# The f32 sums of T for each group's seven products: made by VectorE at the end of an item instead of by GpSimd

### Which function is being tuned?

```python
x = x + attn(layernorm(x))     # x: (8, 4096, 1024) f32
x = x + ffn(layernorm(x))

def attn(x):
    q = einsum('bsd,kd->bsk', x, Wq) + bq
    k = einsum('bsd,kd->bsk', x, Wk) + bk
    v = einsum('bsd,vd->bsv', x, Wv) + bv
    scores = einsum('bqk,bsk->bqs', q, k) / sqrt(1024)
    sign_mask = sign(scores) + (sign(scores) == 0)
    masked = where(causal, scores * sign_mask, -inf)      # |scores|
    weights = softmax(masked, axis=2)
    return einsum('bqs,bsv->bqv', weights, v) @ Wo.T + bo
```

### What does the change do?

The three kinds of operations that make a T job's sums in `ftmp` (two additions over T's bf16 halves, and the four steps of `combine_right`) are taken out of GpSimd's `sums` and issued by VectorE, in `sums_t`, at the end of its step for the same item; the first job comes ahead of VectorE's first low part. VectorE waits for the low part of the job before (`s_flo`, the buffer's last reader) and for the load of T (`s_tk`). The jobs of kind "F" stay on GpSimd.

```diff
@@ -1448,6 +1448,26 @@
                 e.scalar_tensor_tensor(o, o, b_li.ap()[:, s:s + 1], xrow(f).ap(),
                                        op0=OP.mult, op1=OP.add).then_inc(s_fin, 1)
 
+        def sums_t(n):
+            if n not in sums_at or jobs[sums_at[n]][0] != "T":
+                return
+            q = sums_at[n]
+            _, k, half, _, _, _ = jobs[q]
+            if q > 0:
+                e.wait_ge(s_flo, q)
+            e.wait_ge(s_tk[k % 2], 32 * (k // 2 + 1))
+            t = tk[k % 2][half]
+            e.tensor_tensor(bass.AP(ftmp, 0, [[4096, 128], [512, 3], [256, 2], [1, 256]]),
+                            bass.AP(t, 0, [[4096, 128], [256, 3], [2048, 2], [1, 256]]),
+                            bass.AP(t, 1024, [[4096, 128], [256, 3], [2048, 2], [1, 256]]),
+                            op=OP.add)
+            e.tensor_tensor(bass.AP(ftmp, 7 * 512, [[4096, 128], [256, 2], [1, 256]]),
+                            bass.AP(t, 768, [[4096, 128], [2048, 2], [1, 256]]),
+                            bass.AP(t, 768 + 1024, [[4096, 128], [2048, 2], [1, 256]]),
+                            op=OP.add)
+            e.drain()
+            combine_right(e, ftmp, 512).then_inc(s_fc, 1)
+
         def first_tokens(n):
             if n == NI - 15:
                 e.wait_ge(s_fs, 16 * NJ)
@@ -1470,7 +1490,9 @@
             update(n)
             if 0 < i <= 4 and not odd:
                 c_mixlow(e, 0, i - 1)
-
+            sums_t(n)
+
+        sums_t(-1)
         low(0)
         for p in range(NP):
             more = p + 1 < NP
@@ -1561,23 +1583,12 @@
         def sums(n):
             q = sums_at[n]
             kind, k, half, _, _, _ = jobs[q]
-            if kind == "F":
-                e.wait_ge(s_fl, 64 * (k + 1))
-                if k < 4:
-                    e.sem_inc(s_fc, 1)
-                    return
-            else:
-                e.wait_ge(s_tk[k % 2], 32 * (k // 2 + 1))
-                t = tk[k % 2][half]
-                e.tensor_tensor(bass.AP(ftmp, 0, [[4096, 128], [512, 3], [256, 2], [1, 256]]),
-                                bass.AP(t, 0, [[4096, 128], [256, 3], [2048, 2], [1, 256]]),
-                                bass.AP(t, 1024, [[4096, 128], [256, 3], [2048, 2], [1, 256]]),
-                                op=OP.add)
-                e.tensor_tensor(bass.AP(ftmp, 7 * 512, [[4096, 128], [256, 2], [1, 256]]),
-                                bass.AP(t, 768, [[4096, 128], [2048, 2], [1, 256]]),
-                                bass.AP(t, 768 + 1024, [[4096, 128], [2048, 2], [1, 256]]),
-                                op=OP.add)
-                e.drain()
+            if kind == "T":
+                return
+            e.wait_ge(s_fl, 64 * (k + 1))
+            if k < 4:
+                e.sem_inc(s_fc, 1)
+                return
             combine_right(e, ftmp, 512).then_inc(s_fc, 1)
 
         def lows(n):
```

### Where does the old version spend its time?

One profiled execution on the slowest core, in us unless ns is written; L12 is line 12 of the kernel. 1 busy time (PEld: TensorE's weight loads), 2 busy tenths in 40 slices (PEclk: granted clock), 3 DMA queues, 4 the chain that ended last, 5 costly groups with the idle time before them and its releaser, 6 DMA issues.

```text
span 3235.0 us, 48201 instructions; the slowest of 8 cores (3212.4 to 3235.0 us)
## 1 busy us (share of the span) xinstructions
PE 3147.2 (97%) x17626; PEld 1725.2 (53%) x17626; DVE 1683.4 (52%) x2472; ACT 1160.2 (36%) x1908; POOL 634.0 (20%) x339
## 2 busy tenths in 40 slices
PE   7999999999969999999999999999999999999999
PEld 3444444444546666666666666665444544444444
DVE  6577664111255646455554445344556536665664
ACT  3355554111223232323323332233565633333322
POOL 7410000122353505232332323000100000000000
PEclk9999999999989999999999999999999999999999
DMA  4335666354655365535726655431843363233231
GB/s 164 120 131 183 192 207 208 117 202 149 210 202 189 122 204 167 197 123 187 248 90 204 204 185 170 165 110 66 267 150 137 124 219 132 108 127 117 104 118 65
DMA packets 155686, 516.56 MB, mean 160 GB/s; under 512 B 13888, under 2 KB 14144, under 8 KB 150208
## 3 DMA queue, kind: packets, MB, share of 16 engines
q1 hardware_dynamic: 136832, 444.27, 41.6%
q0 software_dynamic: 18624, 69.21, 5.6%
HBM read 353.00 MB, written 160.43 MB: 159 GB/s over the span
## 4 chain that ended last, share of the span: by engine, by line
PE 76%; DMA 6%; DVE 6%; ACT 3%; DVEq 2%; issue 2%; POOL 2%; SPq 1%; POOLq 1%; ACTq 1%
PE ps L503 13%; PE ps L506 13%; PE ps L505 13%; PE ps L1307 5%; PE ps L1306 5%; PE ps L1305 5%; PE ps L1751 3%; PE ps L1750 3%; PE ps L1749 3%; DMA yk<-yops 3%; PE ps L1282 1%; ACT yt L723 1%; PE ps L164 1%; PE ps L166 1%; PE ps L165 1%
## 5 line engine op out<-in xcount | busy, mean ns | idle before, releaser
L1305 PE MATMUL ps<-uk,b_ph 128*128 128x512 bf16 x1056 | 401.8, 380 | 0.0
L1306 PE MATMUL ps<-uk,b_ph 128*128 128x512 bf16 x1056 | 401.6, 380 | 0.0
L1307 PE MATMUL ps<-uk,b_pl 128*128 128x512 bf16 x1056 | 401.5, 380 | 0.0
L1439 DVE SCALAR_TENSOR_TENSOR b_o<-b_o,b_al,ps 128x512 f32<-128x512 f32 x224 | 164.4, 743 | 141.2 <-PE ps L1307 140.4
L503 PE MATMUL ps<-yk,ts 128*128 128x256 bf16 x832 | 227.1, 273 | 0.0
L505 PE MATMUL ps<-yk,ts 128*128 128x256 bf16 x832 | 227.1, 273 | 0.0
L506 PE MATMUL ps<-yk,ts 128*128 128x256 bf16 x832 | 227.1, 273 | 0.0
L1368 DVE TENSOR_TENSOR b_a<-ps,b_sn 128x256 f32<-128x256 f32 x156 | 66.2, 424 | 285.8 <-PE ps L506 285.8
L631 PE MATMUL ps<-yt,mrow 128*128 128x512 bf16 x512 | 196.4, 384 | 5.2 <-DVE yt L695 5.2
L633 PE MATMUL ps<-yt,mrow 128*128 128x512 bf16 x512 | 196.5, 384 | 0.0
L632 PE MATMUL ps<-yt,mrow 128*128 128x512 bf16 x512 | 196.4, 384 | 0.0
(11 more groups left out here) (199 smaller groups left out, 6819.1 us busy)
## 6 DMA issues: line engine op xcount, KB each, us to landing
yk<-yops SPq DMA_DIRECT2D x180, 512.0 KB, 13.7
uk<-uops SPq DMA_DIRECT2D x120, 512.0 KB, 8.4
yops<-yt SPq DMA_DIRECT2D x32, 1024.0 KB, 8.9
yl<-yops SPq DMA_DIRECT2D x42, 512.0 KB, 9.9
xin<-x SPq DMA_DIRECT2D x32, 512.0 KB, 10.0
tops<-tout SPq DMA_DIRECT2D x32, 512.0 KB, 6.0
uops<-uout SPq DMA_DIRECT2D x16, 1024.0 KB, 4.8
tk<-tops SPq DMA_DIRECT2D x16, 1024.0 KB, 12.3
```

The source lines that it names most:

```text
L1305: e.matmul(out, ph[:, ks], uh, start=kc == 0, stop=False)
L1306: e.matmul(out, ph[:, ks], ul, start=False, stop=False)
L1307: t = e.matmul(out, pl[:, ks], uh, start=False, stop=kc == nk // 128 - 1)
```

### How long did it take before?

| | |
|---|---|
| median of 3 runs | 3265.76 us (3234.63 to 3504.95) |
| the profiled execution's own time | 3236.52 us |
| its span, slowest core | 3235.0 us (cores from 3212.4) |
| TensorE matmuls, busy | 3147.2 us, 97% |
| VectorE, busy | 1683.4 us, 52% |
| ScalarE, busy | 1160.2 us, 36% |
| GpSimd, busy | 634.0 us, 20% |
| mean granted TensorE clock, this core | 0.992 |

### What happened to the run time?

The kernel now needs 1.6% more time.

| kernel | time, us | against the kernel before |
|---|---|---|
| changed | 3303.2 (median of 4; 3289.42 the lowest) | ratio 1.0162, 95% interval 1.0107 to 1.0217 |
| changed, beside the kernel before on another chip | 3282.85 and 3293.74 | before there: 3240.25 to 3266.76 |

The change makes the kernel slower, by 1.6% in the first comparison and by 0.9% in the second (mean of two against mean of six). (Executions in which the cores of one die ran at a much lower clock are left out of the ratios, and of the second line.)

What follows compares the result with a forecast made beforehand. TensorE, busy 97% of the span, was taken as the bound. Six groups +12 us, first group about 5 back, two others 1 each: +5 us, from 3245 to 3250 us, 3222 to 3288 in 8 cases of 10.

Steps and rivals of the forecast that it cites:

- only 20 us could be won: Sums stage, 870 to 2000 us: TensorE waits 19.8 us for VectorE's low parts, 0.6% of the span; more can't be won.
- the first halves' sums, six items ahead of a group, are covered by TensorE's work: First half's job in each group: TensorE's scores and values cover VectorE's sums, 5.5 us a job, VectorE being 52% busy.
- the second halves' sums stand at the wrong place, just ahead of the maximum: Opening pair of a group: the second half's job adds 5.5 us on VectorE, the late engine there.
- 2 us of TensorE for each of six openings, +12: Group openings: 5.5 us added, less collision and xfin returns, counted as some 2 us more of TensorE in six groups.
- give back 1 us each: Two groups other than the first: each was to return 1 us of TensorE's time in the forecast sum.
- the sum: Whole kernel: +12 us for six groups, about 5 back from the first, 1 each from two others; +5 us.
- The collisions between VectorE and GpSimd: Group openings: less collision with GpSimd returns 1.5 to 2.5 us; the finishing operation takes 2.06 or 7.86 us.
- the first group gives about 5 us back: First group of the sums stage: it had the longest waits and gives back about 5 us.
- its xfin waits go: VectorE's wait for xfin, 15.6 us in 8 waits, goes with GpSimd's sums; 0.9 us returned at an opening.
- The way to the slower side: Strongest slower case: full second-half cost plus load wait, 7 x 5.5 + 10 - 5 = 44 us, 3289 us; slower by over 2%: 0.03.
- every second-half job reaching TensorE in full: Slower case, group openings: all seven second-half jobs cost TensorE their whole 5.5 us, 7 x 5.5.
- a wait for T's load ahead of the first sums: Slower case, stage start: first sums, ahead of the first low part, wait for T, loaded at 880.5 us; 10 us.

### Why was the prediction wrong?

The main cause of the measured slowdown: VectorE makes the sums of each group's second half just ahead of the maximum of the group's opening item, and TensorE waits for that maximum through the exponential, the high part and the low part. With the same sums on VectorE issued one step later, behind the pair's maxima, the attention stage took 1406.9 us instead of 1425.7 (1398.6 before) and the kernel 1.0023 of the time before instead of 1.0162.

- That TensorE's waits set the gain and the loss, and that only 20 us could be won: right as a bound of the gain. Those 20 us of waits became 38 to 41.
- That the first halves' sums, six items ahead of a group, are covered by TensorE's work: right. With only the second halves' sums back on GpSimd, TensorE waited 7.1 us for low parts at the six openings behind the first group, hardly more than before (6.6), and with only the first halves' sums back 24 (22.6 in the changed kernel).
- That the second halves' sums stand at the wrong place, just ahead of the maximum: right, and the step that failed was its size. The prediction counted 2 us of TensorE for each of six openings, +12. Measured on core 0 were 2.9 us more of wait each (3.9 against 1.1 before, 17.1 in six) and some 1.6 us of lost clock each (9.5 in six), +26.6. Nor did the two openings that had waited over 2 us before give back 1 us each, as the sum had it: they wait 3.9 us now, as the others do.
    - The clock was not in the sum at all. The granted clock fell to 0.97 or 0.93 over 50 us at every opening, where before the change it had done so at one of six. That adds some 9.5 us to the 17.1 of the waits.
    - The collisions between VectorE and GpSimd had the wrong sign. The prediction took 1.5 to 2.5 us off for them, since GpSimd has less to do. The finishing operation ahead of the maximum got only 0.4 us shorter (3.90 against 4.27 us), and GpSimd's bias addition, no longer held up behind the sums, now ran beside VectorE's: the four steps took 4.81 us instead of 2.83. With all bias additions left out, which takes 2.0 us off the sums and 2.3 us off the finishing operation, the six waits were gone. How long they would be without the sums' collision alone was not measured. The Trainium skill ("SBUF — State Buffer", Who interferes with whom) has it that a VectorE instruction with two inputs in SBUF and a GpSimd instruction that reads SBUF exclude one another, the second standing still until the first is through. The rows agree: the low part (L1412) and the update of the output (L1439), with one input in PSUM, keep their 0.69 and 0.75 us, and steps with both inputs in SBUF stretch, as from 2.83 to 4.81 us here.
- That the first group gives about 5 us back, as its xfin waits go: wrong. It cost 6.1 us more on core 0, 3.8 as the median of the eight. The first job stands ahead of the first low part; its four steps took 10.72 us beside GpSimd's last operations of the stage before. The xfin waits did go (from 22.5 to 6.2 us on core 0), but VectorE took the time for the sums. With the first job alone back on GpSimd the first group was 4.1 us shorter again.
- The way to the slower side, every second-half job reaching TensorE in full and a wait for T's load ahead of the first sums, 44 us and 3289 us, had the first mechanism right. The load's wait didn't come: the first sums started at 870.01 us, right behind the last copy of the stage before. The 880.5 us that the prediction took for the load was when GpSimd, coming straight from a bias addition, got to its first sums. That 3289 us is so close to the fastest run, 3289.42, is luck: the stage lost 27 us and not 44, and the rest went with the lower clock on a pair of cores. As for its chance, the trace before showed VectorE idle only 0.61 us ahead of the maximum at the fourth opening, so little of the 5.5 us could be hidden on VectorE itself.
- The rest, up to the 3303.2 us that were measured, goes with the lower clock on pairs of cores (0.81 in one stretch of core 4, ahead of the stage). It is in no sum, and whether the change has a part in it is not settled. On another chip the changed kernel was 30 us slower than the one before, close to the stage's 27.

### What carries over to other kernels?

Work moved to an engine with spare time costs what the chain behind its place costs, not its share of the span: look at what the engine does next, who waits for that, and how late it may be (here some 2.6 us, an estimate from one opening). Put such work behind the operation that others wait for; issuing it one step later took away 19 of 27 us. And when two engines hinder each other, work taken from one lets its next operation start earlier, and that one may meet the moved work.

### What was not expected of the hardware?

- Each wait of 3.9 us at a group's opening on core 0 was followed by a stretch at the lower clock: some 1.6 us lost for 2.9 us of added wait. In the kernel with the sums one step later, whose waits there are 1.5 to 2.1 us, the granted clock of the same openings is 1.00 in all six windows. Before the change two waits were as long as 2.2 and 2.3 us; behind one the clock fell (0.97), behind the other it did not (1.00).
- VectorE's four steps of 512 columns took 2.83 us alone, 4.81 us beside a bias addition of GpSimd and 10.72 us beside two of these and the last operation of the stage before.
- Without GpSimd's bias additions, 32 of 2.4 us on an engine that is busy 15% of the span, the changed kernel's attention stage is 44.5 us shorter (1381.2 instead of 1425.7 us), and 17 us shorter than that of the kernel before.
